# A message-passing kernel: VectorE's one-hots, counts and radial steps moved by a slot

## The chip, the cores and the metric

The kernel runs on one core of a Trainium2 chip. The metric is device time in microseconds, as the median of several runs. The core's engines are TensorE (PE), VectorE (DVE), ScalarE (ACT), GpSimd (POOL) and SyncE (SP), each with its own instruction queue. They meet at semaphores.

## What is computed

There are 1250 nodes with 512 features each (384 of them are 128 vectors of three components, 128 are scalars) and 40000 edges, sorted by receiver `dst`. The reference, cut to what matters:

```python
s_j = silu(x_j[:, 384:] @ W1 + b1) @ W3 + b3                    # per node, gathered by src
rbf = sqrt(2/R_CUT) * sin(n * pi * r / R_CUT) / r               # per edge, 20 harmonics
edge_basis = rbf * cutoff(r) @ W2 + b2                          # E x 384
s1, s2, s3 = split(s_j * edge_basis)
v_msg = v_j * s1[:, :, None] + s3[:, :, None] * edge_attr1[:, None, :]
x = x + segment_sum([v_msg, s2], dst)                           # first sum, over edges
# second block: for each edge a function h of the sender's new row alone, summed at the receiver
x = x + segment_sum(h(x[src]), dst)
out = layernorm(x_in + x)
```

Since the second block's message depends on the sender alone, the kernel computes it once for each node, and sums it with a matrix of counts: how many edges go from node s to node d.

## The kernel before

**Ahead of the loop** a table with one row of 640 numbers for each node is written to memory: the three vector components already multiplied by one filter, and the two other filters.

**The loop.** The 40000 edges are 313 tiles of 128, taken as 157 pairs (`PAIRS`). One turn of every engine's loop is one *slot*, and slot i is pair i's. Three pairs are a *group* (`GP` = 3, `LG` = 52 groups); so a slot is the first, second or third of its group. The engines do this:

- GpSimd (`gather`, L569) gathers the table rows of a pair's senders with two indirect DMAs into one of eight row buffers. It waits for `summed` of the pair eight before it.
- VectorE (`messages`, L1029 and L1032) waits for the gather and for the basis product of its pair, and multiplies the rows by the basis in PSUM.
- TensorE (`sum_pass`) in slot i waits for the products of pair i, then makes the basis product of pair i+2 (L1291), then sums pair i into 32 receiver rows with one-hot matrices (`add_up`, L1323, L1329). In second slots it adds the carry of the group before (L1313) and combines that group's sums (L1337). In second and third slots it makes the counts of the group before (`count`, L1303): two tiles in the second slot, four in the third. In even slots it turns a stack of radial features (L1284).
- ScalarE makes the keys for the counts (L688, L697), copies stacks and sums out of PSUM, and computes the sines (`sine`) and a copy of the waves (`copy_wave`).

**VectorE's other jobs in the loop**, all behind the messages of their slot:

- `sender_hots(n)` (L1018): one-hot matrix of the senders of group n, read by TensorE's `count(n)` a group later. It overwrites that of group n-2, so it waits until `count(n-2)` is done, which ends TensorE's slot 3n-1.
- `add_counts(n-2)` (L1044): adds the counts of group n-2 from PSUM bank 6 to a table in SBUF. It waits for the same `count(n-2)`; the next `count(n-1)` waits for it.
- `receiver_hots(n+1)` (L1006, L1009): one-hot matrices of the receivers of the next group, and their products with the edge attributes. They are read by `add_up` from slot 3n+3 on.
- Radial steps: the edges' radial features are made in eight pieces of 20 pairs. For each piece there are six steps: `angles` (L889), `near` (L895), `remainder` (L900), `scaled` (L905), `less_high` (L910) and `low_part` (L915). Between `remainder` and `scaled` lies ScalarE's `sine`, behind `scaled` its `copy_wave`. Piece p must be ready when TensorE turns its first stack, in TensorE's slot 20p-6. Which slots they take is in `piece_slots(k)`: the k-th slot of the 20 of piece p-1 that is not the first of its group. ScalarE takes its slots from the same function, one slot later (`after`).
- Steps of the second block for each of eight blocks of nodes whose sums are complete (`new_x1`, `products`, `dots`, `update`), at fixed slots from `FIRST_SLOT` on (26, 44, 60, 74, 92, 108, 122, 140).

The order is written out by hand: each engine takes its jobs in the order of the code, and VectorE's is that of `message_pass`. Behind the loop come the ninth and tenth block, the second sum and the layernorm.

Of the kernel before, what the change touches and what calls it, by code (L numbers as in the profile page):

```python
# [30 lines left out]
PIECE_PAIRS = 20  # L31
# [12 lines left out]
def build(nc, x, src, dst, ea, ew, W1, b1, W2, b2, W3, b3, U, V, Wu1, bu1, Wu2, bu2, out):  # L44
# [15 lines left out]
    PAIRS = -(-NT // 2)  # L60
    QUADS = -(-PAIRS // 2)
    PIECES = -(-PAIRS // PIECE_PAIRS)
    PIECE_TILES = 2 * PIECE_PAIRS
    PIECE_QUADS = PIECE_TILES // QUAD
    GP = GROUP // 2
    NG = -(-PAIRS // GP)
    LG = PAIRS // GP
# [20 lines left out]
    with ExitStack() as ctx:  # L88
# [215 lines left out]

        def piece_slots(k):

            return {[s for s in range(PIECE_PAIRS * (p - 1), PIECE_PAIRS * p) if s % GP][k]: p for p in range(1, PIECES)}

        def after(slots):

            return {s + 1: p for s, p in slots.items()}
# [284 lines left out]
        def _(act):  # L596
# [107 lines left out]
            def take_total(n):  # L704
# [2 lines left out]
                    act.wait_ge(L["stored"], 64 * (n - STAGES + 1))  # L707
                a.copy(stage[:, n % STAGES, :], bank[4 + n % 2][:, 0:C]).then_inc(L["sums_taken"], 1)

            sine_at, copy_at = after(piece_slots(2)), after(piece_slots(4))  # L710

            def take_x1T(w):
                act.wait_ge(B["x1T_turned"], w + 1)
# [119 lines left out]
        def _(dve):  # L833
# [51 lines left out]
            def angles(p):  # L885
                if p >= 2:
                    dve.wait_ge(L["stack_turned"], PIECE_QUADS * (p - 1))
                    dve.wait_ge(L["wave_copied"], p - 1)
                v.tensor_tensor(piece_cells(p, 1), per_edge(r_c, p),  # L889
                                harmonic[:, :].unsqueeze(1).to_broadcast((P, PIECE_TILES, N_RBF)), ALU.mult  # L890
                                ).then_inc(L["angle_made"], 1)

            def near(p):
                dve.wait_ge(L["angle_made"], p + 1)
                v.tensor_scalar(piece_cells(p, 2), piece_cells(p, 1), MAGIC, MAGIC, ALU.add, ALU.subtract  # L895
                                ).then_inc(L["turn_near"], 1)

            def remainder(p):
                dve.wait_ge(L["turn_near"], p + 1)
                v.tensor_tensor(piece_cells(p, 1), piece_cells(p, 1), piece_cells(p, 2), ALU.subtract  # L900
                                ).then_inc(L["turn_made"], 1)

            def scaled(p):
                dve.wait_ge(L["sin_made"], p + 1)
                v.tensor_tensor(piece_cells(p, 1), piece_cells(p, 1), per_edge(coef_c, p), ALU.mult  # L905
                                ).then_inc(L["wave_made"], 1)

            def less_high(p):
                dve.wait_ge(L["wave_made"], p + 1)
                v.tensor_tensor(piece_cells(p, 2), piece_cells(p, 1), high_half(p, 1), ALU.subtract  # L910
                                ).then_inc(L["less_high_made"], 1)

            def low_part(p):
                dve.wait_ge(L["less_high_made"], p + 1)
                v.tensor_tensor(piece_cells(p, 0), piece_cells(p, 2), high_half(p, 2), ALU.subtract  # L915
                                ).then_inc(L["low_made"], 1)
# [84 lines left out]
            def receiver_hots(n):  # L1001
                t, b = tiles_of(n), n % 2
                T = t.stop - t.start
                if n >= 2:
                    dve.wait_ge(L["summed"], pairs_by(n - 2))
                v.tensor_tensor(hot[:, b, 0:T, 0, :], node_no[:, 0:SPAN].unsqueeze(1).to_broadcast((P, T, SPAN)),  # L1006
                                rel_c[:, t].unsqueeze(2).to_broadcast((P, T, SPAN)), ALU.is_equal).then_inc(L["hot_made"], 1)
                dve.wait_ge(L["hot_made"], 2 * n + 1)
                v.tensor_tensor(hot[:, b, 0:T, 1:4, :], hot[:, b, 0:T, 0:1, :].to_broadcast((P, T, 3, SPAN)),  # L1009
                                ea_c[:, :, t].rearrange("p k j -> p j k").unsqueeze(3).to_broadcast((P, T, 3, SPAN)),  # L1010
                                ALU.mult).then_inc(L["hot_made"], 1)

            def sender_hots(n):
                t, b = tiles_of(n), n % 2
                T = t.stop - t.start
                if n >= 2:
                    dve.wait_ge(L["counted"], n - 1)
                v.tensor_tensor(src_hot[:, b, :, 0:T], node_wide[:, :, 0:T],  # L1018
                                slow_c[:, t].unsqueeze(1).to_broadcast((P, P, T)), ALU.is_equal).then_inc(L["src_hot_made"], 1)
# [17 lines left out]
            def add_counts(n):  # L1037
                dve.reg_load(base_reg, base_i[0:1, n:n + 1])
                at = dve.snap(base_reg, min_val=0, max_val=LAST_BASE)
                dve.wait_ge(L["counted"], n + 1)  # L1040
                if n:
                    dve.wait_ge(L["counts_taken"], n)
                into = counts[:, :, bass.ds(at, SPAN)]
                v.tensor_tensor(into, into, bank[6][:, 0:KEYS].rearrange("p (s d) -> p s d", s=NW), ALU.add  # L1044
                                ).then_inc(L["counts_taken"], 1)
# [23 lines left out]
            def update(w):  # L1069
# [11 lines left out]
            block_steps = [(new_x1, at_slots(0)), (products, at_slots(9)), (dots, at_slots(10)), (update, at_slots(13))]  # L1081

            steps_at = [(angles, piece_slots(0)), (near, piece_slots(1)), (remainder, piece_slots(2)),
                        (scaled, piece_slots(4)), (less_high, piece_slots(5)), (low_part, piece_slots(6))]

            def message_pass(rows_in=None):
                if rows_in is not None:
                    angles(0)
                    near(0)
                    remainder(0)  # L1090
                scaled(0)
                less_high(0)
                low_part(0)
                receiver_hots(0)
                for i in range(PAIRS):
                    messages(i, rows_in)
                    n = i // GP
                    if i % GP == 0 and n < LG:
                        sender_hots(n)
                    if i % GP == 0 and 2 <= n <= LG:  # L1100
                        add_counts(n - 2)
                    if i % GP == 1 and n + 1 < LG:
                        receiver_hots(n + 1)
                    for step, slots in steps_at:
                        if i in slots:
                            step(slots[i])
                    if rows_in is None:
                        for step, slots in reversed(block_steps):
                            if i in slots:
                                step(slots[i])  # L1110
                for n in range((PAIRS - 1) // GP - 1, LG):
                    add_counts(n)

            dve.wait_ge(S["uv_made"], 1)
# [401 lines left out]
```

## Time and profile before

| | us |
|---|---|
| median of 3 runs | 581.88 (581.63 to 582.02) |
| the profiled execution's own time | 584.83 |
| its span, first to last instruction | 583.0 |
| PE busy | 491.3 (84%) |
| DVE busy | 478.0 (82%) |
| ACT busy | 427.8 (73%) |
| POOL busy | 373.6 (64%) |

Busy time is the union of an engine's instructions; register, branch and semaphore instructions do not count. An idle time that stands before an instruction is put down to whatever released it. A wait is called "issue" when the profile shows nothing that the engine waited for.

### The profile page before, as it was taken

The numbers are of one execution on the slowest core, as the hardware profiler recorded it, in microseconds if no ns is written. First come the engines' busy times: TensorE is split into PE (matmuls) and PEld (weight loads), VectorE is DVE, ScalarE is ACT, GpSimd is POOL, SyncE is SP. The second block draws the span as 40 slices with busy tenths as digits, with TensorE's granted clock in tenths as the row PEclk, the third lists the DMA queues.
The fourth block names the chain that finished last, engine by engine and source line by source line (L and its number), as shares of the span: only waits on it lengthen the run. The fifth ranks groups of instructions, "written<-read, shape, count | busy, mean of one in ns | idle before, by whom it ended". The sixth has DMA issues, their size and how long they took to land.

```text
span 583.0 us, 14727 instructions
## 1 busy us (share of the span) xinstructions
PE 491.3 (84%) x5301; PEld 287.4 (49%) x5309; DVE 478.0 (82%) x795; ACT 427.8 (73%) x814; POOL 373.6 (64%) x405
## 2 busy tenths in 40 slices
PE   5865888889878988889879978989888974899996
PEld 3422445446445645546545645646555642454442
DVE  4787998998899879999999999899989883625773
ACT  2353988898979977989998998988988984153100
POOL 9837777777777777777777766777777702345100
PEclk9555999999999988999999999999999998899999
DMA  8936888888888888888888887887888812301121
GB/s 238 325 146 194 254 254 258 276 272 256 271 265 252 263 273 255 255 280 268 261 245 277 257 265 224 262 255 220 251 264 278 262 44 55 104 16 46 50 99 43
DMA packets 48069, 125.84 MB, mean 216 GB/s; under 512 B 9539, under 2 KB 22409, under 8 KB 47985
## 3 DMA queue, kind: packets, MB, share of 16 engines
q0 software_dynamic: 25120, 102.91, 56.9%
q1 hardware_dynamic: 18433, 15.76, 8.8%
q10 hardware_dynamic: 4432, 6.10, 3.2%
q8 instruction: 47, 0.77, 0.6%
q14 instruction: 37, 0.30, 0.2%
HBM read 112.73 MB, written 12.00 MB: 214 GB/s over the span
## 4 chain that ended last, share of the span: by engine, by line
PE 38%; DVE 30%; issue 12%; ACT 9%; DMA 5%; POOL 4%; DVEq 1%; ACTq 1%; POOLq 0%
PE psum L1457 11%; DVE side L1032 8%; DVE side L1029 6%; PE psum L1291 5%; PE psum L1303 5%; PE psum L1329 5%; ACT side L688 3%; PE psum L1323 3%; ACT scratch L697 3%; DMA xw<-in_x 3%; DVE work L1032 2%; PE psum L1349 2%; POOL side L569 2%; DMA side<-node_table,src_c 2%; POOL work L569 2%
## 5 line engine op out<-in xcount | busy, mean ns | idle before, releaser
L569 POOL DMA_INDIRECT side<-node_table,src_c x234 | 236.0, 1009 | 75.9 <-issue 62.2
L688 ACT ACTIVATE side<-key_no,less_key 128x320 bf16<-128x320 f32 x314 | 160.4, 565 | 0.4
L697 ACT ACTIVATE scratch<-side,one_f 128x640 bf16<-128x640 bf16 x157 | 129.2, 823 | 0.0
L1323 PE MATMUL psum<-side,scratch 128*32 128x512 f32 x468 | 125.6, 616 | 0.0
L1291 PE MATMUL psum<-w2s,scratch 128*128 128x384 bf16 x314 | 79.5, 337 | 49.3 <-DVE side L1032 35.7
L1032 DVE TENSOR_TENSOR side<-side,psum 128x768 f32<-128x768 f32 x117 | 110.8, 947 | 0.0
L569 POOL DMA_INDIRECT work<-node_table,src_c x80 | 82.0, 1025 | 36.9 <-issue 30.6
L1329 PE MATMUL psum<-side,scratch 128*32 128x128 f32 x1404 | 100.6, 279 | 0.0
L1029 DVE TENSOR_TENSOR side<-side,psum 128x512 f32<-128x512 f32 x117 | 79.6, 680 | 2.2 <-DMA side<-node_table,src_c 2.1
L1329 PEld LDWEIGHTS psum<-side,scratch 128*32 128x32 f32 x1404 | 72.5, 111 | 0.4
L643 ACT CAST scratch<-psum 128x512 bf16<-128x512 f32 x79 | 46.0, 582 | 32.0 <-PE psum L1284 31.6
L1303 PE MATMUL psum<-scratch 128*128 128x320 bf16 x314 | 66.4, 322 | 0.4 <-ACT scratch L697 0.4
L1457 PE MATMUL psum<-side,scratch 128*128 128x512 bf16 (+1 forms) x293 | 64.9, 379 | 0.4
L1291 PEld LDWEIGHTS psum<-w2s,scratch 128*128 128x128 bf16 x314 | 21.2, 100 | 73.8 <-DVE side L1032 49.6
L1018 DVE TENSOR_TENSOR scratch<-scratch,slow_c 128x768 bf16<-128x768 f16 (+1 forms) x52 | 29.2, 561 | 30.4 <-PE psum L1303 30.3
L1303 PEld LDWEIGHTS psum<-scratch 128*128 128x128 bf16 x314 | 36.1, 151 | 31.3 <-issue 27.6
L1457 PEld LDWEIGHTS psum<-side,scratch 128*128 128x128 bf16 (+1 forms) x300 | 29.3, 98 | 34.3 <-issue 0.2
L1323 PE MATMUL psum<-work,scratch 128*32 128x512 f32 x160 | 43.0, 616 | 0.0
L1313 PE MATMUL psum<-total,scratch 128*32 128x128 f32 x416 | 42.8, 285 | 0.0
L1009 DVE TENSOR_TENSOR scratch<-scratch,ea_c 128x576 f32<-128x576 f32 (+1 forms) x52 | 39.7, 763 | 1.8
L1284 PE MATMUL psum<-ident_bf,scratch 128*64 128x128 bf16 x632 | 34.0, 231 | 7.8 <-ACT work L741 6.3
L1032 DVE TENSOR_TENSOR work<-work,psum 128x768 f32<-128x768 f32 x40 | 37.8, 946 | 0.0
(222 smaller groups left out, 756.7 us busy)
## 6 DMA issues: line engine op xcount, KB each, us to landing
side<-node_table,src_c POOLq DMA_INDIRECT x234
sum_rows<-stage SPq DMA_DIRECT2D x208, 16.0 KB
sum_rows<-zeros_bf SPq DMA_DIRECT2D x1, 2688.0 KB, 19.9
node_table<-work ACTq DMA_DIRECT2D x8, 320.0 KB, 3.4
scratch<-sum_rows SPq DMA_DIRECT2D x10, 256.0 KB, 4.7
work<-sum_rows SPq DMA_DIRECT2D x10, 256.0 KB, 2.7
out<-xw SPq DMA_DIRECT2D x9, 256.0 KB
xw<-in_x ACTq DMA_DIRECT2D x1, 1728.0 KB
```

Of the source, the lines that this page charges most:

```text
L569: g.indirect_dma_start(out=rows[i % SLOT_PAIRS][:, j, :], out_offset=None, in_=node_table, in_offset=bass.IndirectOffsetOnAxis(ap=src_c[:, ...
L643: a.copy(stacks[:, q % STACK_BUFS].rearrange("p t e -> p (t e)"), bank[7]).then_inc(L["stack_taken"], 1)
L688: a.activation(key_off[:, b, j, :], key_no[:, :], ACT.Abs, bias=less_key[:, t:t + 1]).then_inc(L["key_off_made"], 1)
L697: a.activation(key_hot[:, n % 2, t:t + 2, :], key_off[:, b, :, :], ACT.Relu, bias=one_f[:, :], scale=-1.0).then_inc(L["key_hot_made"], 1)
L1029: v.tensor_tensor(rows[s][:, :, C3:TW], rows[s][:, :, C3:TW], psum[:, q, C:C3], ALU.mult).then_inc(L["products_made"], 1)
L1032: v.tensor_tensor(vec, vec, psum[:, q, 0:C].unsqueeze(2).to_broadcast((P, 2, 3, C)), ALU.mult).then_inc(L["products_made"], 1)
L1291: last = mm(bank[2 * (i % 2) + j][:, 0:C3], stacks[:, (i // 2) % STACK_BUFS, 2 * (i % 2) + j, :], w2s[:, :], start=True, stop=True)
L1303: last = mm(bank[6][:, 0:KEYS], src_hot[:, n % 2, :, t], key_hot[:, n % 2, t, :], start=t == 0, stop=True, skip_group_check=True)
L1313: mm(bank[4 + n % 2][part * SPAN:(part + 1) * SPAN, k * C:(k + 1) * C], shift[:, n, :], total[:, k * C:(k + 1) * C], start=False, stop=Tru ...
L1323: mm(bank[b][j * SPAN:(j + 1) * SPAN, :], hot[:, n % 2, t + j, 0, :], rows[s][:, j, 0:4 * C], start=first, stop=True, skip_group_check=True)
L1329: last = mm(bank[b][(2 + j) * SPAN:(3 + j) * SPAN, k * C:(k + 1) * C], hot[:, n % 2, t + j, 1 + k, :], rows[s][:, j, 4 * C:5 * C], start=f ...
L1457: last = mm(bank[out_bank(d)], countsT[0:n, r, s, d * P:(d + 1) * P], update_parts[0:n, s, k, :], start=(r == 0 and s == 0 and k == 0), st ...
```

## The change

The first slot of a group now has the radial steps, the second `add_counts` and `sender_hots` (in this order), the third `receiver_hots`. The count that `add_counts` takes in slot 3n+1 is the same as that which it took in slot 3n. The radial steps of the first piece go to the slots 0, 2, 4, 6, 8, 10 and those of later pieces to first slots, one a group: 15, 18, 21, 24, 27, 30 for the second, then from 36, 57, 75, 96, 117 on. The steps of the blocks stay in their slots.

```diff
         def piece_slots(k):
 
-            return {[s for s in range(PIECE_PAIRS * (p - 1), PIECE_PAIRS * p) if s % GP][k]: p for p in range(1, PIECES)}
+            first = [s for s in range(PIECE_PAIRS) if s % 2 == 0]
+            return {(first if p == 1 else [s for s in range(PIECE_PAIRS * (p - 1) - 5, PAIRS) if s % GP == 0])[k]: p
+                    for p in range(1, PIECES)}
...
-            sine_at, copy_at = after(piece_slots(2)), after(piece_slots(4))
+            sine_at, copy_at = after(piece_slots(2)), after(piece_slots(3))
...
             steps_at = [(angles, piece_slots(0)), (near, piece_slots(1)), (remainder, piece_slots(2)),
-                        (scaled, piece_slots(4)), (less_high, piece_slots(5)), (low_part, piece_slots(6))]
+                        (scaled, piece_slots(3)), (less_high, piece_slots(4)), (low_part, piece_slots(5))]
...
-                    if i % GP == 0 and n < LG:
+                    if i % GP == 1 and n >= 2:
+                        add_counts(n - 2)
+                    if i % GP == 1 and n < LG:
                         sender_hots(n)
-                    if i % GP == 0 and 2 <= n <= LG:
-                        add_counts(n - 2)
-                    if i % GP == 1 and n + 1 < LG:
+                    if i % GP == 2 and n + 1 < LG:
                         receiver_hots(n + 1)
...
-                for n in range((PAIRS - 1) // GP - 1, LG):
+                for n in range((PAIRS - 2) // GP - 1, LG):
                     add_counts(n)
```

## Rows read from the trace of the kernel before

**Rows 1.** Stretches: start:end, length, then busy us and count by engine, clock, DMA share, GB/s.
```profile
53.60:154.60 101.00, 85.23 (x1133) 51.03 (x1132) 94.20 (x144) 88.29 (x168) 77.50 (x78) 0.98 0.85 263
154.60:480.80 326.20, 285.63 (x3622) 177.31 (x3622) 296.42 (x473) 293.67 (x563) 233.50 (x231) 0.98 0.81 250
480.80:583.00 102.20, 87.06 (x445) 42.90 (x444) 52.43 (x109) 26.06 (x54) 24.94 (x20) 0.95 0.18 59
```
**Rows 2.** Waits of the stretch 154.6 to 480.8: total us, times, longest us.
```profile
DVE scratch L1018 <- PE psum L1303: 26.8, 27, 2.5
...
PE psum L1291 <- DVE side L1032: 24.9, 36, 2.2
...
PE psum L1291 <- DVE work L1032: 8.8, 10, 1.8
```
**Rows 3.** Order of time, 356.8 to 366: start, us, engine, line, [idle before <-releaser].
```profile
356.86 0.68 DVE L1029 TENSOR_TENSOR side<-side,psum 128x512 f32<-128x512 f32 x1
...
358.32 0.68 DVE L1029 TENSOR_TENSOR side<-side,psum 128x512 f32<-128x512 f32 x1
358.92 0.94 DVE L1032 TENSOR_TENSOR side<-side,psum 128x768 f32<-128x768 f32 x1
360.67 0.56 DVE L1018 TENSOR_TENSOR scratch<-scratch,slow_c 128x768 bf16<-128x768 f16 x1 [0.81 <-PE psum L1303]
...
359.87 0.76 PE L1303 MATMUL psum<-scratch 128*128 128x320 bf16 x4
```
**Rows 4.** VectorE's groups by form, whole run: count | busy, mean ns | idle before <-releasers.
```profile
L1009 DVE TENSOR_TENSOR scratch<-scratch,ea_c 128x576 f32<-128x576 f32 x51 | 38.7, 759 | 1.8
...
L1018 DVE TENSOR_TENSOR scratch<-scratch,slow_c 128x768 bf16<-128x768 f16 x51 | 28.5, 559 | 28.9 <-PE psum L1303 28.8
...
L1044 DVE TENSOR_TENSOR work<-work,psum 128x320 f32 x52 | 25.4, 489 | 8.2 <-PE psum L1303 6.2
L1006 DVE TENSOR_TENSOR scratch<-node_no,rel_c 128x192 f32<-128x192 f16 x51 | 18.0, 353 | 0.0
...
L900 DVE TENSOR_TENSOR scratch<-scratch 128x800 f32<-128x800 f32 x8 | 7.9, 985 | 0.0
...
L1029 DVE TENSOR_TENSOR side<-side,psum 128x512 f32<-128x512 f32 x117 | 79.6, 680 | 2.2 <-DMA side<-node_table,src_c 2.1
```
**Rows 5.** GpSimd's gathers by form, whole run.
```profile
L569 POOL DMA_INDIRECT side<-node_table,src_c x234 | 236.0, 1009 | 75.9 <-issue 62.2 <-PE psum L1329 13.6
L569 POOL DMA_INDIRECT work<-node_table,src_c x80 | 82.0, 1025 | 36.9 <-issue 30.6 <-PE psum L1329 6.3
```
**Rows 6.** GpSimd's waits, whole run: total us, times, longest us.
```profile
POOL work L569 <- issue: 30.6, 68, 10.2
POOL side L569 <- PE psum L1329: 13.6, 30, 1.7
POOL work L569 <- PE psum L1329: 6.3, 12, 1.1
```
**Rows 7.** The gathers' durations in ns (min/median/max), first and last start.
```profile
L569 POOL DMA_INDIRECT side<-node_table,src_c x234: 942/948/1755, 51.7 to 464.7; - x117
L569 POOL DMA_INDIRECT work<-node_table,src_c x80: 942/949/1757, 45.0 to 456.9; - x80
```
**Rows 8.** Order of time, 95 to 100: second gather of pair 18, and its messages.
```profile
95.32 0.95 POOL L569 DMA_INDIRECT side<-node_table,src_c  x1 [0.30 <-issue]
...
99.36 0.69 DVE L1029 TENSOR_TENSOR side<-side,psum 128x512 f32<-128x512 f32 x1
```
**Rows 9.** Order of time, a gather of the late stretch that waits for a row buffer.
```profile
357.12 0.94 POOL L569 DMA_INDIRECT side<-node_table,src_c  x1 [1.04 <-PE psum L1329]
```
**Rows 10.** Order of time, the loop's last gather and last message product.
```profile
464.74 0.95 POOL L569 DMA_INDIRECT side<-node_table,src_c  x1 [0.30 <-issue]
...
479.92 0.94 DVE L1032 TENSOR_TENSOR side<-side,psum 128x768 f32<-128x768 f32 x1
```
**Rows 11.** Order of time, 75 to 79.5: a radial step and the gather beside it.
```profile
76.21 0.98 DVE L910 TENSOR_TENSOR scratch<-scratch 128x800 f32<-128x800 f32 x1
...
76.30 1.71 POOL L569 DMA_INDIRECT side<-node_table,src_c  x1 [0.30 <-issue]
```

## Prediction

> **What bounds the kernel now.** I read the busy time by stretches first [rows 1]. The loop over 157 pairs of edge tiles is the kernel: it ends with VectorE's last message product at 480.8 us, and the 102.2 us behind it hold the block's tail, which the change does not touch. I cut the loop at 154.6 us into an early and a late stretch, because VectorE's waits for gathers all lie in the first. In both, every engine is over nine tenths busy if one counts what it cannot avoid; no engine is an obvious bound.
>
> The waits of the late stretch [rows 2] say how VectorE and TensorE hang together. VectorE stands 26.8 us in front of `sender_hots` (L1018) for TensorE's counting product (L1303). TensorE stands 24.9 + 8.8 = 33.7 us for VectorE's messages (L1032). Each waits for the other. One group shows how [rows 3]: VectorE finished its messages of a first slot at 358.92 + 0.94 = 359.86, waited, and began L1018 at 360.67, when the L1303 of TensorE's slot before (359.87 to 360.63) was done. The wait of 0.81 us stands between two slots' messages, so TensorE gets the next products later.
>
> The waits by form [rows 4] put the whole of it at 28.9 us before 51 of the L1018, 8.2 before L1044, and only 2.2 before L1029, 2.1 of which are a gather's landing. So the gathers seem no bound. The rows of GpSimd correct that [rows 5 to 7]. Its 314 gathers are busy 236.0 + 82.0 = 318.0 us. The idle time before them is 75.9 + 36.9 = 112.8 us; 10.2 is the start (first gather at 45.0), and 313 x 0.30 = 93.9 is the gap that stands between any two of them [rows 8]. What is left, 112.8 - 10.2 - 93.9 = 8.7 us, is all that GpSimd really waits for a free slot of the ring of eight row buffers (such a wait is in [rows 9]; 42 gathers have TensorE's L1329 as releaser, most at the bare 0.30 [rows 6]). From 45.0 on, the gathers take 318.0 + 93.9 = 411.9 us of the 420.6 that they last. Thus GpSimd's queue is the next bound, 8.7 us away.
>
> **The change part by part.** No instruction is added, removed or resized, on any queue; VectorE's busy time and all DMAs stay. SP's queue and GpSimd's queue keep their orders. ScalarE's `sine` and `copy_wave` move with VectorE's radial steps: the sine of pieces 2 to 7 comes one or two slots earlier (slot 22 for 24, 64 for 65, 124 for 125), always one slot behind `remainder` and two ahead of `scaled`, as before.
>
> *(a) `sender_hots` and `add_counts` one slot later.* Both need the count that TensorE ends in its slot 3n-1. Now they come behind the messages of slot 3n, then behind those of 3n+1. Between lies one more pair of messages, 1.46 us from the start of one slot's messages to that of the next where nothing stands between (356.86 to 358.32), and a radial step where there is one, 0.98 us [rows 3, 4]. The wait in the group shown is 0.81 us, the mean over the 39 groups of the late stretch is 26.8/39 = 0.69 us, both under 1.46. The messages of slot 3n+1 need basis products that TensorE issues at the start of its slot 3n-1, so VectorE can still come up early, but by no more than what slot 3n-1 lasts beyond 1.46. I cost the remaining wait at nothing when VectorE is not running far ahead. Removed: 26.8 us of VectorE's time in the late stretch; in the early stretch 2 to 4 us more (28.9 for 51 of the 52 in the whole run). Bounds: 0 removed (the wait comes back as a wait for the basis) to 28.9 + 8.2 us, both operations' waits.
>
> *(b) Their consumers.* `count(n-1)` in TensorE's slot 3n+1 needs `add_counts(n-2)`, which is now in VectorE's slot of the same number instead of the one before. TensorE starts that slot when the messages are there, and then has the basis, the sums, the carry and `combine` ahead of the count, while `add_counts` needs 0.49 us [rows 4] right behind the messages. Cost zero; that order hides it. Without that cover it would be 0.49 in each of 50 groups, 25 us. The sender one-hots of group n are read a whole group later: zero.
>
> *(c) `receiver_hots` (0.35 + 0.76 us) in the third slot instead of the second.* It stands behind messages 3n+2, and its reader, TensorE's slot 3n+3, waits for messages 3n+3 anyway: zero. If TensorE had to wait for it, the bound is 1.11 us a group.
>
> *(d) Radial steps into first slots.* Between the same neighbours, five of 0.98 us and one smaller a piece. The slots become equal: before, a bare third slot held 1.46 us and a second slot with a radial step 1.46 + 0.35 + 0.76 + 0.98 = 3.55 us, a little less as neighbours overlap; now the three hold 2.4 (with a radial step), 2.5 and 2.5 us. The last step of a piece ends in slot 30, 51, 72, ..., 132, TensorE turns the piece's first stack in slot 34, 54, 74, ..., 134, in time. Where a block's update (three short operations) falls into a first slot that has a radial step, TensorE still waits once for some 1 us; that is so today in second slots. Value zero, bounds -5 to +5 us.
>
> **The sum.** VectorE's late stretch without the wait is 326.2 - 26.8 = 299.4 us. TensorE's without its wait for VectorE is 326.2 - 33.7 = 292.5 us. So by these two alone the loop would end about 27 us earlier. But GpSimd's 411.9 us stand: the last gather, now over at 464.74 + 0.95 = 465.7 [rows 10], can't be over before 465.7 - 8.7 = 457.0. The early stretch shows how close VectorE can follow: the second gather of a pair ended at 95.32 + 0.95 = 96.27, and VectorE, standing for it, began the messages at 99.36, 3.1 us later [rows 8]. The last pair's messages then begin at 460.1 and are done 1.5 us later, at 461.6, instead of 480.86 [rows 10]. That is 19.2 us, the most that the change can bring as long as gathers keep their length. The early stretch, which already goes at the gathers' pace, brings nothing.
>
> VectorE (299.4 us for 117 slots, 2.56 a slot) and TensorE (2.50) then run 2 to 5% under GpSimd's 411.9/157 = 2.62 us a pair. They are so near that the ring will now and then be full: I let half of the 8.7 us stay, 4.3 us. Gain: 19.2 - 4.3 = 14.9, about 15 us. The profiled execution took 584.83 us, with a span of 583.0; it becomes 569.9 with a span of 568.0. The median of the runs is 581.88, 2.95 us under the profiled one, so the forecast is 581.9 - 15 = 566.9 us.
>
> **A price that can move: the stretched gather.** Most gathers take 0.948 us, the longest 1.755 [rows 7]; together they are 318.0 - 314 x 0.948 = 20.3 us over. A stretched one [rows 11] began at 76.30, 0.09 us into a radial step (L910, 76.21 to 77.19), and took 1.71. Seen so, a gather that starts inside a VectorE operation on two SBUF tensors waits for its end. The loop has 51 L1009 and 35 radial operations of that kind, 86; today the cost is 20.3/86 = 0.24 us each. The change moves them against the gathers' beat.
> The Trainium skill ("SBUF — State Buffer", section "SBUF: two separate sides") calls the second port pair of VectorE and GpSimd an exclusive lock, which a VectorE operation with two SBUF inputs holds for its whole length. By that rule the change could lengthen the very queue that bounds it, and the trace agrees: a stretch of 0.76 us under a 0.98 us operation.
>
> **Rivals.**
> *1. The wait comes back at TensorE (20%).* If VectorE, now without its stop, runs up to the two-slot lead and waits again in each group, say 0.5 us in 39 groups, the late stretch is 299.4 + 19.5 = 318.9 us, a gain of 7.3: 574.6 us. For it: TensorE needs only 7 us less than VectorE in that stretch, and its second and third slots are its long ones. Against: with even slots it gets products each 2.5 us.
> *2. The gathers are stretched more (9%, slower).* Once VectorE follows the landings, its phase against the gathers is fixed, and each of the 86 operations may hit. At 20.3 + 19.2 = 39.5 us of stretch, 0.46 each, nothing is gained; that is where this decides. At 0.6 each it is 51.6 us, 12 us worse: 594 us. The limit is 86 x 0.81 = 69.7. Against: the early stretch runs at the gathers' pace today and shows no more stretch than the late one.
> *3. The change doesn't do what it says (5%, within 0.2%).* The stop moves from L1018 to L1044 or to TensorE's count, as in (b) without cover, 25 us lost for 27 won: 581.9 us.
> *4. The same mechanism with luckier phases* is inside the forecast: with 10 us of stretch instead of 20.3 and no ring waits it is 552 to 558 us; I give under 561 us 5%.
>
> **How the numbers follow.** The forecast's case (gathers set the pace, up to 571 us, its lucky 5% under 561 included) has 66%; its own range is 561 to 571, rival 1 (571 to 580) 20%, rival 3 5%, rival 2 9%. Faster by over 0.2% (1.2 us, about what this kernel's measurement can tell): 0.86; within: 0.05; slower: 0.09. A range of 561 to 576 leaves out the lucky 5%, rivals 2 and 3 and a few per cent of rival 1; I take 561 to 576.5.
>
> **What would show it.** The wait of L1018 and L1044 for L1303 falls from 28.9 + 6.2 us to under 5; a small one before whichever of the two comes first would do no harm. L1029 gets waits for gathers, 5 to 15 us, where it had 2.2. GpSimd's excess idle falls from 8.7 to about 4, its busy time stays at 318. TensorE's 33.7 us of waiting for VectorE in the late stretch falls by some 15. VectorE's last L1032 ends near 465.5, and the tail stays at 102 us. It is wrong if GpSimd's busy time changes by over 5 us (rival 2 or luck), if L1303 stays a releaser with 10 us or more (rival 1), or if TensorE shows a wait for L1044.

## The result, and the profile after

The changed kernel takes 564.5 us (median of 10 runs, 561.2 to 570.4) where the kernel before, on the same chip, takes 582.6 (10 runs). The ratio is 0.9675, with a 95% interval of 0.9635 to 0.9715; it compares the means of the fast runs (564.6 and 583.6 us), and so leaves out the one slow run of 570.4. In the medians the gain is 18.1 us; the forecast was 15 us less, 566.9 us, in a range of 561 to 576.5.

The profiled execution took 564.9 us with a span of 563.1 us, 19.9 less than before. The stretches of the changed kernel, in the form of [rows 1] (start:end, length, then busy us and count of PE, PEld, DVE, ACT, POOL, then the clock, DMA share, GB/s), cut at the loop's last message product:

```profile
154.60:462.60 308.00, 280.94 (x3646) 175.60 (x3645) 292.72 (x473) 295.13 (x568) 232.41 (x232) 1.00 0.86 265
462.60:563.10 100.50, 85.95 (x413) 41.58 (x420) 51.49 (x109) 24.16 (x50) 25.32 (x20) 0.94 0.19 59
```

VectorE's busy time in the late stretch is about as before (296.4, now 292.7), but the stretch is 308.0 us long instead of 326.2. It now ends at 462.6 where it ended at 480.9. The tail is 1.7 us shorter, and the loop starts 1.3 us earlier (the first gather at 43.7 instead of 45.0). Both vary from execution to execution: over the kernels below, whose code is the same there, the tail has 98.9 to 102.2 us and the first gather stands at 43.8 to 46.9. From the first gather to the last message product the profiled execution has 418.9 us where it had 435.9. These 17.0 us are the change.

VectorE's groups by form, and then its wait for the count (total us, times, longest). L1020, L1046 and L1031 are the lines that [rows 4] has as L1018, L1044 and L1029:

```profile
L1020 DVE TENSOR_TENSOR scratch<-scratch,slow_c 128x768 bf16<-128x768 f16 x51 | 28.1, 552 | 0.0
L1031 DVE TENSOR_TENSOR side<-side,psum 128x512 f32<-128x512 f32 x117 | 79.8, 682 | 15.5 <-DMA side<-node_table,src_c 14.8 <-PE psum L1293 0.3
L1031 DVE TENSOR_TENSOR work<-work,psum 128x512 f32<-128x512 f32 x40 | 27.2, 681 | 6.9 <-PE psum L1293 3.4 <-DMA work<-node_table,src_c 3.3
```

```profile
DVE work L1046 <- PE psum L1305: 3.7, 1, 3.7
```

The wait for the count is gone: 28.9 us before 51 of the sender one-hots is now 0.0. The one wait of L1046 that is left, 3.7 us, lies behind the loop. In place of the wait for the count stand waits for gathers, 14.8 + 3.3 = 18.1 us, where there were 2.3.

GpSimd's gathers in the form of [rows 5], and the wait that has the longest one, at the start:

```profile
L571 POOL DMA_INDIRECT side<-node_table,src_c x234 | 234.3, 1001 | 71.3 <-issue 67.1 <-PE psum L1331 4.3
L571 POOL DMA_INDIRECT work<-node_table,src_c x80 | 83.9, 1049 | 33.5 <-issue 32.2 <-PE psum L1331 1.2
```

```profile
POOL work L571 <- issue: 32.2, 76, 9.4
```

Busy 318.2 us as before. Idle 104.8, less the 9.4 at the start and 93.9 of fixed gaps, leaves 1.5 us, and no wait for TensorE's sums (L1331) is longer than the bare gap of 0.3. It is the rounding of 0.30: in the trace the 313 gaps have 0.305 us each, and none is over 0.31. Taken so, GpSimd's slack before was 7.1 us and not 8.7, in 11 gaps. GpSimd now issues gathers without a pause from the first to the last.

The group that shows the new order (start, us, engine, line; the count's first half is left out):

```profile
352.46 0.77 PE L1305 MATMUL psum<-scratch 128*128 128x320 bf16 x4
...
353.12 0.68 DVE L1031 TENSOR_TENSOR side<-side,psum 128x512 f32<-128x512 f32 x1
353.71 0.95 DVE L1034 TENSOR_TENSOR side<-side,psum 128x768 f32<-128x768 f32 x1
354.58 0.48 DVE L1046 TENSOR_TENSOR work<-work,psum 128x320 f32 x1
354.98 0.55 DVE L1020 TENSOR_TENSOR scratch<-scratch,slow_c 128x768 bf16<-128x768 f16 x1
```

TensorE's count ends at 353.23. VectorE is then in the second slot's messages and asks for the count at 354.58, 1.35 us later. In [rows 3] it asked at 359.86 and got it at 360.63.

And the end of the loop, VectorE's last two messages and GpSimd's last gather:

```profile
458.42 0.69 DVE L1031 TENSOR_TENSOR side<-side,psum 128x512 f32<-128x512 f32 x1 [0.75 <-DMA side<-node_table,src_c]
...
461.06 0.69 DVE L1031 TENSOR_TENSOR side<-side,psum 128x512 f32<-128x512 f32 x1 [1.09 <-DMA side<-node_table,src_c]
461.67 0.95 DVE L1034 TENSOR_TENSOR side<-side,psum 128x768 f32<-128x768 f32 x1
...
456.50 0.95 POOL L571 DMA_INDIRECT side<-node_table,src_c  x1 [0.30 <-issue]
```

The last gather ends at 457.45 and VectorE, waiting for it, starts at 461.06, 3.6 us later. In [rows 10] 14 us lay between the two. The chain of work that ended last says it in one line, first before and then after. GpSimd (POOL) had 4% of it and has 24%:

```profile
PE 38%; DVE 30%; issue 12%; ACT 9%; DMA 5%; POOL 4%; DVEq 1%; ACTq 1%; POOLq 0%
```

```profile
PE 32%; POOL 24%; issue 13%; DVE 11%; ACT 11%; DMA 7%; ACTq 1%; DVEq 0%; POOLq 0%
```

### The profile page after: what moved, and what is told of

The parts are those of the page before. It is cut to its first block, busy times and chain, and to the rows that moved or that the text cites. A ratio compares the mean times of both kernels' runs of the same rounds, so it can differ in the third digit from the quotient of the medians.

```text
span 563.1 us, 14728 instructions
## 1 busy us (share of the span) xinstructions
PE 480.6 (85%) x5301; PEld 282.4 (50%) x5309; DVE 473.4 (84%) x795; ACT 427.0 (76%) x815; POOL 374.2 (66%) x405
## 4 chain that ended last, share of the span: by engine, by line
PE 32%; POOL 24%; issue 13%; DVE 11%; ACT 11%; DMA 7%; ACTq 1%; DVEq 0%; POOLq 0%
POOL side L571 18%; PE psum L1459 12%; POOL work L571 6%; DMA side<-node_table,src_c 5%; ACT side L690 4%; PE psum L1331 4%; PE psum L1293 3%; PE psum L1305 3%; ACT scratch L699 3%; DVE side L1034 3%; DMA xw<-in_x 2%; PE psum L1325 2%; DVE side L1031 2%; PE psum L1351 2%; DVE scratch L1155 1%
## 5 line engine op out<-in xcount | busy, mean ns | idle before, releaser
L1325 PE MATMUL psum<-side,scratch 128*32 128x512 f32 x468 | 123.1, 605 | 1.8 <-DVE side L1034 1.8
L1034 DVE TENSOR_TENSOR side<-side,psum 128x768 f32<-128x768 f32 x117 | 110.8, 947 | 0.0
L571 POOL DMA_INDIRECT work<-node_table,src_c x80 | 83.9, 1049 | 33.5 <-issue 32.2
L1331 PE MATMUL psum<-side,scratch 128*32 128x128 f32 x1404 | 98.4, 275 | 0.0
L1031 DVE TENSOR_TENSOR side<-side,psum 128x512 f32<-128x512 f32 x117 | 79.8, 682 | 15.5 <-DMA side<-node_table,src_c 14.8
L1331 PEld LDWEIGHTS psum<-side,scratch 128*32 128x32 f32 x1404 | 71.1, 109 | 0.0
L1459 PE MATMUL psum<-side,scratch 128*128 128x512 bf16 (+1 forms) x293 | 66.5, 385 | 0.5 <-issue 0.2
L1305 PE MATMUL psum<-scratch 128*128 128x320 bf16 x314 | 65.4, 318 | 0.4 <-ACT scratch L699 0.4
L1305 PEld LDWEIGHTS psum<-scratch 128*128 128x128 bf16 x314 | 36.0, 151 | 30.6 <-issue 25.9
L1325 PE MATMUL psum<-work,scratch 128*32 128x512 f32 x160 | 43.8, 627 | 0.0
L1286 PE MATMUL psum<-ident_bf,scratch 128*64 128x128 bf16 x632 | 33.7, 229 | 11.4 <-ACT work L743 9.5
L1011 DVE TENSOR_TENSOR scratch<-scratch,ea_c 128x576 f32<-128x576 f32 (+1 forms) x52 | 39.8, 765 | 1.8
L1286 PEld LDWEIGHTS psum<-ident_bf,scratch 128*64 128x64 bf16 x632 | 20.9, 112 | 34.7 <-issue 31.9
L1034 DVE TENSOR_TENSOR work<-work,psum 128x768 f32<-128x768 f32 x40 | 37.8, 946 | 0.0
```

Source lines behind the costliest of these rows:

```text
L571: g.indirect_dma_start(out=rows[i % SLOT_PAIRS][:, j, :], out_offset=None, in_=node_table, in_offset=bass.IndirectOffsetOnAxis(ap=src_c[:, ...
L1031: v.tensor_tensor(rows[s][:, :, C3:TW], rows[s][:, :, C3:TW], psum[:, q, C:C3], ALU.mult).then_inc(L["products_made"], 1)
L1034: v.tensor_tensor(vec, vec, psum[:, q, 0:C].unsqueeze(2).to_broadcast((P, 2, 3, C)), ALU.mult).then_inc(L["products_made"], 1)
L1286: last = mm(bank[7][h * WINDOW:(h + 1) * WINDOW, j * P:(j + 1) * P], window(QUAD * q + j, h), ident_bf[:, :], start=True, stop=True)
L1305: last = mm(bank[6][:, 0:KEYS], src_hot[:, n % 2, :, t], key_hot[:, n % 2, t, :], start=t == 0, stop=True, skip_group_check=True)
L1325: mm(bank[b][j * SPAN:(j + 1) * SPAN, :], hot[:, n % 2, t + j, 0, :], rows[s][:, j, 0:4 * C], start=first, stop=True, skip_group_check=True)
```

## The experiments

My theory: before, one ring of waits set the late stretch. A ring is a chain of waits that leads back to the instruction where it began. This one goes from the count of TensorE's third slot to VectorE's first slot, to the messages of the second slot, to TensorE's second and third slots and back to the count. The change takes that ring away, and the loop then falls to the pace of the gathers and no further. The rival: the gain comes from slots of equal length (parts c and d), or VectorE or TensorE bounds the changed loop.

### Each part by itself

**Counts and sender one-hots alone in the second slot.**

```diff
 kernel before
-                    if i % GP == 0 and n < LG:
-                        sender_hots(n)
-                    if i % GP == 0 and 2 <= n <= LG:
-                        add_counts(n - 2)
+                    if i % GP == 1 and n >= 2:
+                        add_counts(n - 2)
+                    if i % GP == 1 and n < LG:
+                        sender_hots(n)
...
-                for n in range((PAIRS - 1) // GP - 1, LG):
+                for n in range((PAIRS - 2) // GP - 1, LG):
                     add_counts(n)
```

> The kernel before with one part of the change: add_counts and sender_hots in the second slot, all else as before. Theory (the gain is the wait for the count taken away, up to the pace of the gathers): VectorE's wait for the counting product falls from 36 us to under 8, but second slots are crowded (1.46 + 1.1 + 1.1 us, and 0.9 with a radial step), so TensorE waits more for the messages; 566 to 576 us. Rival (the gain is from evening the slots out, not from the wait): no gain or a loss, 580 us or more.

Measured: 570.5 us, ratio 0.978 (0.975 to 0.982). This is the theory's case. VectorE's waits for the count in the loop are gone, and it waits for gathers instead:

```profile
DVE side L1029 <- DMA side<-node_table,src_c: 20.0, 25, 1.6
```

So this part alone already brings the loop to the gathers' pace: no gap between two gathers is over 0.32 us. What it lacks against the full change is in the gathers: they are busy 324.3 us here and 318.2 there. The second slots now hold the most work, so the slots are less equal than before, and it gains all the same; that speaks against the rival.

**Receiver one-hots alone in the third slot.**

```diff
 kernel before
-                    if i % GP == 1 and n + 1 < LG:
+                    if i % GP == 2 and n + 1 < LG:
                         receiver_hots(n + 1)
```

> The kernel before with receiver_hots alone moved, from the second slot to the third. Theory: VectorE comes to the next first slot 1.06 us later after the messages of the third, so the count (mean wait 0.69 us) is mostly done: the wait falls to 5 to 15 us, 567 to 575 us. If only moving the counts themselves takes the wait away, 580 to 584 us. Rival (evening): a part of the gain as well, 572 to 578 us.

Measured: 577.3 us, ratio 0.991 (0.987 to 0.994), and the wait for the count falls only to 22.0 us:

```profile
DVE scratch L1018 <- PE psum L1303: 22.0, 23, 1.8
```

So there is some cover from 1.06 us of other work ahead of the count, but less than I expected. The time fits the rival's figure as well as it misses mine (567 to 575), so this run alone does not separate the two. There is a third reading. In the profiled loop before, TensorE's granted clock is at the lower of its two levels (1.2 instead of 2.4 GHz) in four short stretches, 13.0 us in all from the seventh pair's products to the last; in this run it never is. A part of the 5.8 us can be the clock's.

**Radial steps alone in first slots.**

```diff
 kernel before
+            first = [s for s in range(PIECE_PAIRS) if s % 2 == 0]
+            return {(first if p == 1 else [s for s in range(PIECE_PAIRS * (p - 1) - 5, PAIRS) if s % GP == 0])[k]: p
...
```

> The kernel before with the radial steps alone moved into first slots (with ScalarE's sine and copy). Theory: the wait for the count stays, 25 to 36 us, as nothing has come between the messages of the third slot and sender_hots: 578 to 586 us. Rival (evening): first slots now hold everything but receiver_hots, slower, 585 us or more, or if it is the radial steps that gained, under 575 us.

Measured: 610.8 us, ratio 1.046 (1.039 to 1.053). I had expected 578 to 586 us, no harm worth speaking of, and this part is 28 us slower by itself. The time lies where I had put the rival (585 us or more). The rows show the ring of waits at work (order of time; first TensorE, then VectorE):

```profile
357.52 0.49 PE L1293 MATMUL psum<-w2s,scratch 128*128 128x384 bf16 x2
...
361.25 0.50 PE L1293 MATMUL psum<-w2s,scratch 128*128 128x384 bf16 x2 [0.86 <-DVE side L1034]
...
363.10 0.49 PE L1305 MATMUL psum<-scratch 128*128 128x320 bf16 x2
...
364.43 0.50 PE L1293 MATMUL psum<-w2s,scratch 128*128 128x384 bf16 x2
...
365.85 0.76 PE L1305 MATMUL psum<-scratch 128*128 128x320 bf16 x4
```

```profile
357.27 0.56 DVE L1020 TENSOR_TENSOR scratch<-scratch,slow_c 128x768 bf16<-128x768 f16 x1 [0.44 <-PE psum L1305]
357.88 0.49 DVE L1046 TENSOR_TENSOR work<-work,psum 128x320 f32 x1
358.28 0.98 DVE L902 TENSOR_TENSOR scratch<-scratch 128x800 f32<-128x800 f32 x1
359.19 0.55 DVE L1068 TENSOR_REDUCE work<-work 128x128 f32<-128x384 f32 x1
359.65 0.68 DVE L1031 TENSOR_TENSOR side<-side,psum 128x512 f32<-128x512 f32 x1
360.24 0.95 DVE L1034 TENSOR_TENSOR side<-side,psum 128x768 f32<-128x768 f32 x1
```

VectorE gets the count and starts at 357.27. From there it has one-hots, counts, the radial step, a block step and the messages of the second slot, to 361.19. TensorE, waiting, starts its second slot at 361.25 and ends the next count at 365.85 + 0.76 = 366.61. One turn is 9.3 us for three pairs, in a group that also has steps of a block on both engines; the mean over the late stretch is 8.8. The radial step stands in the ring with its full 0.98 us. Before, it stood in second and third slots, behind the messages that the ring goes through. VectorE's wait for the count is then 56.0 us in all.

The place in the ring need not explain all of the 28 us. From the seventh pair's products to the last, in the form of [rows 1], first the kernel before and then this one:

```profile
70.50:480.90 410.40, 357.37 (x4590) 221.34 (x4592) 375.04 (x594) 367.96 (x704) 298.06 (x296) 0.98 0.82 253
```

```profile
72.10:508.90 436.80, 365.89 (x4588) 226.71 (x4590) 376.69 (x594) 369.02 (x705) 293.85 (x296) 0.96 0.79 237
```

For the same work TensorE is busy 366 us here and 358 before, as its clock is at the lower level for 37.1 us of that time and for 13.0 before. TensorE's slots stand in the ring, so some 8 us of the 28 can be the clock's. Whether the longer waits brought the clock down was not tested.

**The change with the counts back in the first slot** (receiver one-hots in the third, radial steps in first slots).

> The changed kernel with sender_hots and add_counts back in the first slot (receiver_hots in the third, radial steps in first slots). Theory: receiver_hots in the third slot gives most of the cover, 5 to 15 us of wait for the count remain; 566 to 573 us. If part (a) of the change is all of the gain: 580 us or more.

Measured: 607.3 us, ratio 1.043 (1.038 to 1.049). Without part (a) the other two parts lose 24 us, so none of the gain stands without it. My expectation of 566 to 573 was wrong, since I had not put the radial step's place into the ring. As with the radial steps alone, some of the loss can be the clock's: it is at the lower level for 27.3 us of that time. The wait for the count is 49.9 us:

```profile
DVE scratch L1020 <- PE psum L1305: 49.9, 40, 3.1
```

**The change with the receiver one-hots back in the second slot.**

> The changed kernel with receiver_hots back in the second slot (counts and sender one-hots there too, radial steps in first slots). Theory (what decides is that the counts stand behind the second slot's messages; the rest only evens the slots): the wait for the count stays under 5 us, the second slot is heavier (1.46 + 1.1 + 1.1 us), the gathers still set the pace: 563 to 570 us. Rival (the receiver one-hots in the third slot are needed for the gain): 575 us or more.

Measured: 567.9 us, ratio 0.974 (0.970 to 0.978), VectorE waiting 17.7 + 3.5 = 21.2 us for gathers and, in the loop, not for the count:

```profile
DVE side L1031 <- DMA side<-node_table,src_c: 17.7, 28, 2.0
```

So the order of sizes is: counts moved 12.6 us (570.5 against 583.1), radial steps on top of that 2.6, receiver one-hots on top of both 3.4. Each of the last two is within the scatter of these runs. Together they are 6.0 us and clear of it: the intervals of the ratios are 0.9745 to 0.9822 with the counts alone and 0.9635 to 0.9715 with all three. In the profiled executions the loop is 6.3 us shorter (425.2 and 418.9) and the gathers are busy 6.1 us less.

### What the pace is set by

**A quarter of the gathers left out.** These kernels multiply old rows again in place of 77 of the 314 gathers, so their sums are wrong.

```diff
-                for j in range(2):
+                for j in range(1 if i // SLOT_PAIRS % 2 else 2):
                     g.indirect_dma_start(
```

In the kernel before:

> The kernel before, which leaves out the second gather of a pair on every second use of a row buffer (77 of the 314 gathers; the old rows are multiplied again, so the sums differ). Theory (before, the late stretch is held by the ring count, VectorE's first slot, messages, TensorE, and the gathers bound the early stretch alone): GpSimd gets 96 us of slack, the time falls by 0 to 8 us only, to 574 to 582 us. Rival (gathers bound all along): 20 us or more less.

Measured: 583.3 us against 583.1, ratio 0.999 (0.996 to 1.002). GpSimd now stands 105.3 + 31.6 us for free row buffers, and the kernel is no faster for it:

```profile
POOL side L569 <- PE psum L1330: 105.3, 80, 2.7
```

In the changed kernel:

> The changed kernel, which leaves out the same 77 gathers. Theory (the changed loop goes at the pace of the gathers): VectorE's 18.7 us of waits for gathers go and the loop falls to what VectorE is busy, 390 to 400 us instead of 410: 548 to 558 us. If VectorE or TensorE bound the changed loop already, or the two hand over as slowly: 562 us or more.

Measured: 548.4 us, ratio 0.939 (0.932 to 0.945), 16 us less than with all gathers. VectorE's groups in that kernel, and two stretches to the loop's end, from 154.6 and from 50 us:

```profile
L1035 DVE TENSOR_TENSOR side<-side,psum 128x768 f32<-128x768 f32 x117 | 110.6, 946 | 0.0
L1032 DVE TENSOR_TENSOR side<-side,psum 128x512 f32<-128x512 f32 x117 | 79.4, 679 | 0.7 <-PE psum L1294 0.3 <-DMA side<-node_table,src_c 0.3
```

```profile
154.60:447.40 292.80, 274.79 (x3611) 174.29 (x3611) 285.94 (x464) 288.89 (x559) 169.08 (x166) 1.00 0.68 204
50.00:447.40 397.40, 368.32 (x4805) 229.38 (x4806) 386.19 (x620) 382.32 (x738) 238.47 (x236) 0.98 0.70 211
```

Over the whole loop, the last row, VectorE is busy 386.2 of 397.4 us, 97%. In the late part ScalarE is the busier one, 288.9 of 292.8 us (99%) against VectorE's 285.9 (98%). The same 77 gathers are worth nothing before and 16 us after. So the gathers did not bound the kernel before, and they bound the changed one. Which is next behind them, VectorE or ScalarE, is not shown: no run took work from ScalarE alone. What held the kernel before, the ring of waits, is shown by the counts moved alone (570.5 us).

**VectorE's work cut, and added to.** First, radial steps (and their sine) of the pieces 2 to 7 on one harmonic of 20:

> The changed kernel, where the radial steps of the pieces 2 to 7 (and their sine) work on one harmonic of 20, so the other features are old ones. VectorE has some 28 us less to do. Theory (a gather that starts inside a VectorE operation on two SBUF tensors waits for its end, and the gathers set the pace): the stretch of the gathers falls from 20.6 us by the 6 to 8 us that these operations cost, and the loop by the same: 556 to 560 us. If VectorE bounds the changed loop: 545 us or less. If the stretch has nothing to do with VectorE's operations: 562 to 566 us.

Measured: 563.7 us, ratio 0.964 (0.958 to 0.971), the same as the changed kernel within the scatter. That misses my 556 to 560 and lies where I had put a stretch that has nothing to do with VectorE's operations (562 to 566); the trace decides that question below. VectorE's waits for gathers rose to 31.0 + 7.1 us, so the freed time only became waiting: VectorE does not bound the changed loop. The stretch of the gathers is what their busy time has beyond 314 x 0.948 = 297.7 us. It fell less than I expected, to 314.1 - 297.7 = 16.4 us, since the product of the receiver one-hots (L1011 in the changed kernel, 0.76 us) now caught more of them: 22 gathers for 8.3 us, where the changed kernel has 12 for 5.2. The profiled loop is 415.4 us, 3.5 less.

```profile
L575 POOL DMA_INDIRECT side<-node_table,src_c x234 | 232.3, 993 | 71.3 <-issue 66.7 <-PE psum L1335 4.6
L575 POOL DMA_INDIRECT work<-node_table,src_c x80 | 81.8, 1023 | 35.2 <-issue 33.9 <-PE psum L1335 1.2
```

Second, one more one-hot operation a group, 18 us of VectorE's time (waits left out of the cut):

```diff
+                v.tensor_tensor(extra[:, 0:T, :], node_no[:, 0:SPAN]..., rel_c[:, t]..., ALU.is_equal).then_inc(...)
                 v.tensor_tensor(hot[:, b, 0:T, 0, :], node_no[:, 0:SPAN]..., rel_c[:, t]..., ALU.is_equal)
```

> The changed kernel with one more operation of VectorE in each group: the one-hot of the receivers (L1006, 0.35 us) is made a second time into a buffer that nobody reads, in all 52 x 0.35 = 18 us. Theory (VectorE has 21 us of waits in the loop, most for gathers): most of it is absorbed, and the time grows by 2 to 9 us, 566 to 573 us. If VectorE bounds the changed loop: 18 us more, 582 us.

Measured: 569.4 us, ratio 0.976 (0.970 to 0.981), 5 us for 18. The gathers' busy time grew by 3.1 us to 321.4, which is most of those 5.

### The stretched gather

In the trace of the kernel before, a gather in GpSimd's own time takes 0.948 us. Of the 60 that took over 0.03 us more, 57 ended 0.82 to 0.84 us after the end of a VectorE operation that had begun before them; [rows 11] has one: L910 ends at 77.19, the gather at 78.01. Of the operations so met 54 read two SBUF operands. The other three are `near` (L895), which reads one. The messages (L1029, L1032) read one SBUF tensor and PSUM: 186 gathers started inside them with no other operation begun, and none of these took over 0.03 us more.

**Halves.** The five radial operations and L1011 in two halves each:

```diff
+        def in_parts(op, to, *from_and_how, parts=2):
+            how = from_and_how[-1]
+            n = to.shape[1]
+            for k in range(parts):
+                lo, hi = k * n // parts, (k + 1) * n // parts
+                last = op(to[:, lo:hi], *(x[:, lo:hi] for x in from_and_how[:-1]), how)
+            return last
```

> The changed kernel, with the five radial operations on two SBUF tensors and the product of receiver_hots (L1011) each made in two halves. VectorE gets 91 instructions more. Theory (a gather that starts inside such an operation waits for its end, and can go on at the end of the first half): the stretch of the gathers falls from 20.6 to 10 to 14 us, VectorE's 5 to 9 us of fixed cost are absorbed by its waits for gathers: 556 to 562 us. Rival (the stretch is not tied to the single operation): stretch as before, 564 to 568 us.

```profile
L579 POOL DMA_INDIRECT side<-node_table,src_c x234 | 231.8, 991 | 71.3 <-issue 64.9 <-PE psum L1339 6.4
L579 POOL DMA_INDIRECT work<-node_table,src_c x80 | 80.1, 1001 | 35.3 <-issue 32.5 <-PE psum L1339 2.7
...
L320 DVE TENSOR_TENSOR scratch<-scratch,ea_c 128x288 f32<-128x288 f32 x102 | 42.2, 455 | 1.8
L320 DVE TENSOR_TENSOR scratch<-scratch 128x400 f32<-128x400 f32 x48 | 25.3, 568 | 0.1
```

The gathers are busy 311.9 us, so the stretch is 14.2 us instead of 20.6, as a wait for the end of the single operation would have it. Of 14 gathers that started in a first half with over 0.13 us of it left, 12 ended 0.82 us after that half's end; one waited for the second half too. VectorE pays 2 x 0.455 for 0.76 and 2 x 0.568 for 0.98, about 0.15 us an operation, 13 us in all, and its waits for gathers absorb them. The loop of the profiled execution, first gather to last product, is 412.1 us instead of 418.9. The median is 563.1 us (561.7 to 564.4), ratio 0.967 (0.963 to 0.970): that is outside the 556 to 562 that I had expected, and no difference from the changed kernel that these runs can show.

**The last gather left out**, in the changed kernel; its 128 edges are padding:

> The changed kernel without the last of the 314 gathers, whose 128 edges are all padding (tile 313; its one-hots are zero, so the old rows beside them add nothing, and the output is the same). Theory (the last gather is on the path that sets the end): 1.25 us less, 562.5 to 564 us. If the gathers do not set the end: no difference. The runs of this kernel scatter by a few us, so the profile's end of the loop against its last gather says more than the median.

Measured: 566.4 us, ratio 0.972 (0.968 to 0.976). Neither case is shown: runs of one kernel lie up to 8 us apart here, and one gather is 1.25.

**Radial operations in halves, and the last gather left out:**

> The changed kernel with the radial operations alone in halves, and without the last gather, which is all padding. Theory: the stretch falls to 14 to 17 us and one gather of 1.25 us goes: 557 to 563 us. Rival as for the kernel with all halves: 563 to 567 us.

Measured: 559.8 us (558.1 to 563.5), ratio 0.961 (0.957 to 0.965). The stretch of the 313 gathers is 313.7 - 313 x 0.948 = 17.0 us. This kernel has the lowest median of all kernels with the whole computation. Its interval and that of the changed kernel (0.9635 to 0.9715) overlap by 0.0016, so that it is better by some 4 us is likely, and not shown.

## Why the prediction was right, and where not

- **Part (a), the wait for the count.** Forecast: 28.9 + 6.2 us of waits fall to under 5. Measured: 0.0 before the sender one-hots, and 3.7 behind the loop. Right, and the part alone (570.5 us) shows that it is the cause of most of the gain, 12.6 us. TensorE's clock is not: the loop with the counts alone has four short stretches at the lower level, 13.7 us in all and as many as before, and is 10.7 us shorter in the profiled executions (425.2 and 435.9).
- **The cap by the gathers.** Forecast: at most 19.2 us, since GpSimd is only 8.7 us short of working without a pause. Right: GpSimd has no pause left, VectorE waits 18.1 us for gathers, and leaving out gathers is worth 16 us after and nothing before. The step that found it was to look at GpSimd, which shows 64% busy, and count the 0.30 us gap that stands before each gather as occupied. The early stretch brought nothing, as forecast, but not for the reason given, that the gathers alone set its pace: with a quarter of them left out, the kernel before reached the product of its 40th pair 110.4 us after its first gather, and with all of them at 111.2.
- **The ring waits that stay.** Forecast: half of 8.7 us, 4.3. Measured: none. This is the mis-sized term; it was an estimate from how near the rates lie. Without it the sum is 19.2 us, against 17.0 from the first gather on. The other 2.2 us are the rounding of the gap to 0.30 (1.5), the next point (0.5) and 0.2 us more of stretch. That the forecast of 15 us came so near owes something to luck: the stretch was kept at its old 20.3 us. It was 20.6 in this order, but 26.7 with the counts alone, in a loop 6.3 us longer, and nothing in the forecast told the two apart.
- **How closely VectorE follows.** Forecast: 3.1 us from a gather's end to the messages; 3.6 at the last one.
- **Part (b), the consumers.** Forecast zero; in the loop TensorE shows no wait for L1046.
- **Parts (c) and (d).** Forecast zero, with bounds of -5 to +5 us for the radial steps. On top of (a) each is small, 2.6 and 3.4 us, but together they brought 6.0 us, a third of the gain, through shorter gathers, which the forecast had put at nothing. As a statement about the edit itself it failed: alone, the radial steps cost 28 us, of which some 8 can be the clock's. I had costed a step by the length of slots and not by whether it stands in the ring of waits. The move was harmless only because (a) had opened the ring.
- **Rival 1** (a wait comes back at TensorE): VectorE has no wait for L1305 in the loop, and none of note for the basis. The rival fell.
- **Rival 2** (gathers stretched more): 20.6 us of stretch against 20.3. It did not happen here, but its mechanism is real. In the profiled executions of the kernels whose gathers never pause, the loop follows the stretch: 26.7 us of stretch and 425.2 us of loop with the counts alone, 23.0 and 421.3 with the receiver one-hots back, 20.6 and 418.9 in the changed kernel, 16.4 and 415.4 with short radial steps, 14.2 and 412.1 with halves. The forecast's 86 operations are too few, and so is its limit: gathers were also stretched inside the one-hots L1006 and L1018 and the steps of the blocks. Those of the kinds it counted account for 16.0 of the 20.4 us.
- **Rivals 3 and 4** did not occur.
- **The signs.** VectorE waits 18.1 us for gathers, where 5 to 15 were forecast. TensorE's wait for the messages in the late stretch fell from 33.7 to 12.8 us, by more than the forecast's 15. The last L1034 ends at 462.6 instead of near 465.5, and the tail is 1.7 us shorter.
- **What the forecast left out.** ScalarE is in none of its sums. It is busy 295.1 of the 308.0 us of the changed late stretch, more than VectorE (292.7), and so was as near to being a bound.

## What to carry to other kernels

A wait that goes round through several engines is priced by everything that stands in its ring between the wait's end and the next one, so an edit must be priced by whether it adds to or leaves that ring: the same radial steps cost nothing outside it and 28 us inside, some 8 of them perhaps the clock's. Before forecasting a gain from a removed wait, add the fixed gaps to the busy time of each queue, and leave out no engine; a queue at 64% was 8.7 us away from being the bound, and it took 10 of the 27 us that VectorE's own wait seemed to be worth. What bounds a kernel is best shown by taking the same work away from the kernels before and after.

## What the runs showed of the hardware

A gather that starts inside a VectorE operation on two SBUF operands ends 0.82 us after that operation ends, and so takes up to 1.76 us instead of 0.95. It keeps its 0.95 if under 0.13 us of the operation is left and none of the kind follows at once, and in most cases if it starts in the operation's first 0.03 us. In the kernel before, the three that started in `near` (L895), with one SBUF operand, were held up in the same way. If the operation is cut in two, the gather mostly gets in between the halves. The total is 14 to 27 us in the kernels with all gathers and changes with the order of VectorE's jobs. In the kernels whose gathers never pause, the loop changes with it by nearly the same amount.

From the seventh pair's products to the last, TensorE's granted clock is at its lower level for 13.0 us in the kernel before, never in the changed one, and for 37.1 and 27.3 us in the two kernels with the longest waits for the count. The runs of one kernel scatter more than the three that stood ahead of the prediction (581.6 to 582.0 us): ten of the changed kernel lie between 561.2 and 570.4, ten of the kernel before between 581.6 and 587.5. Whether the phase between the two engines is the reason was not tested.
